# A two-layer network rewritten: weights laid out on the host, layer 0 by head pair and block with the expert precompute dealt between, ALiBi inside the score contraction

## The chip, the cores and the metric

The kernel runs on all 8 cores of one Trainium2 chip, one sequence of 2048 tokens of width 1024 on each; the cores share nothing but the chip. A run's time is the device time of the slowest core in microseconds (us). The arrays that the host hands over, and what it does to their layout, lie outside that time, before and after the change.

## The reference

Four blocks, each on a layer norm of the running state and added to it:

```
x = x + ssd_attention(LN(x))   # in_proj 1024 -> 3*1024 + 16, causal conv of 4 taps, 16 heads of 64,
                               # chunks of 64 tokens: decayed scores inside a chunk, a running state
                               # (64 x 64 per head) between chunks, a norm, out_proj 1024 -> 1024
x = x + moe(LN(x))             # 8 experts without a nonlinearity: h = x w_in[e].T ; y += gate_e * (h w_out[e].T)
                               # hidden 4096, the gates of the two best experts, zero for the others
x = x + attention(LN(x))       # 16 heads of 64, scores / 8 - slope_h * |q - k| (ALiBi), softmax, Wout
x = x + ffn(LN(x))             # U1 (1024 x 256), V1 (256 x 4096), gelu, U2 (4096 x 256), V2 (256 x 1024)
```

Since an expert has no nonlinearity, `w_in[e].T @ w_out[e].T` is one 1024 x 1024 matrix. Both kernels first multiply out these eight matrices (the expert precompute: 4096 matmuls of 128 x 128 by 128 x 512) and then apply each to all tokens (2048 matmuls). Matmuls are in bf16 with f32 sums; the state is f32.

## The kernel before, in words

Every stage is a set of hand-written instruction streams, one for each engine, with semaphores; the stages follow one another, and little of one overlaps the next. The whole state (`xres`, 2048 x 1024 f32) stays in SBUF, and so do the transposed normalised tokens (`lnT`).

1. Weight preparation (`emit_l0_weightprep`, L983): in_proj and out_proj are loaded as f32 blocks, transposed on TensorE against an identity (L1022), evicted and written to DRAM as `ipT` and `opT`, one 128-row block after the other. Then layer norm 0: statistics over all 16 token tiles, then 16 normalisations and transposes (L266, L279, L347, L362, L372).
2. The decay tables: chains of scans, exponentials and 16-partition products on VectorE and ScalarE, 64 tokens at a time (L1121 to L1307).
3. Layer 0 proper, four blocks of 512 tokens. In each, one after the other: 24 column tiles of in_proj (L1439), for each of which SyncE loads its 256 KB of `ipT` anew (four buffers, L1396); 24 convolutions, as matmuls against diagonals built on VectorE (L1453, L1644); transposes (L1467); eight chunks of 64 tokens for all 16 heads (L1486 to L1527); out_proj (L1561). Beside it GpSimd's queue copies `w_out` to a bf16 copy in DRAM (`wo_bf`, L1771), paced by the progress of layer 0.
4. Expert precompute: the state is spilled to DRAM, `w_in` is loaded with a cast into the state's place (`mo_win`, 4 MB bf16 a load, L1827), `wo_bf` is transposed by DMA 128 columns at a time (`mo_woT`, 256 loads, L1845), TensorE multiplies (L1880), the products go to DRAM (`weT`). Then the state is restored, and the apply runs (L2079, evictions L2094 to L2103).
5. QKV, attention, Wout, FFN. A score tile is two matmuls, q k and slope times a table of distances (L790, L794); ScalarE takes the exponential of 512 columns at a time (L826); the weighted sum has 65 stationary columns, of which the last is ones (L800). The FFN alternates V1, gelu and U2 (L491, L512, L501 and L503).

The inner loop of the scores, in which two PSUM banks take turns, is

```
L788  eng.wait_ge(s_ex.h, e0 + g - 1)          # the exponential of tile g-2 has left the bank
L790  eng.matmul(ps, KT[...], QZ[...])          # q k
L794  eng.matmul(ps, diag_slope[...], toep[...])# slope * distance
      ...
L800  eng.matmul(pv, Vtm[...], eS[:, (g-1)%2])  # after the exponential of tile g-1
```

## Time and profile before

| | |
|---|---|
| three runs | 4697.5, 4715.69 and 4729.36 us, median 4715.69 |
| profiled execution, slowest core | span 4697.1 us (the fastest run shown is 4697.5 us, 0.4 us more) |
| cores | 4614.9 to 4697.1 us, mean granted TensorE clock 0.830 to 0.837 |
| TensorE busy | 3264.0 us (69%), 15,667 matmuls |
| VectorE / ScalarE / GpSimd busy | 1169.6 / 1095.6 / 64.8 us |
| DMA | 362 MB moved, mean 77 GB/s |
| chain that ended last | PE 47%, DMA 22%, SyncE's queue 10%, ACT 8%, DVE 5% |

In the profile PE is TensorE, PEld its weight load, DVE VectorE, ACT ScalarE, POOL GpSimd and SP SyncE. A matmul's own duration overlaps that of the next one, so the pitch of a row of matmuls is read from a group's length over its count. PEclk is the granted TensorE clock as a share of its upper level, 2.4 GHz; 0.5 is the lower level, 1.2 GHz. An "idle before" in brackets names who released the engine.

### The profile page before, as it was taken

How to read it: one execution, taken by the hardware profiler on the slowest of the kernel's cores; microseconds unless marked ns; L12 is line 12 of the kernel's file. 1: busy time of each engine (PE TensorE's matmuls, PEld its weight loads, DVE VectorE, ACT ScalarE, POOL GpSimd, SP SyncE). 2: the span in 40 equal slices, each digit the busy share in tenths (PEclk: the TensorE clock that was granted, in tenths of full speed). 3: DMA queues.
4: the chain of work that ended last, by engine and by line, in shares of the span. 5: the costliest groups of instructions: out<-in, count | busy, mean ns of one | idle time of the engine just before them, and what ended most of it. 6: DMA issues, size and time to landing. Idle time of an engine off the chain costs nothing.

```text
span 4697.1 us, 44289 instructions; the slowest of 8 cores (4614.9 to 4697.1 us)
## 1 busy us (share of the span) xinstructions
PE 3264.0 (69%) x15667; PEld 1443.7 (31%) x15667; DVE 1169.6 (25%) x1649; ACT 1095.6 (23%) x1770; POOL 64.8 (1%) x103
## 2 busy tenths in 40 slices
PE   2422553725445397897777789996888888888787
PEld 2310221402213143343333344443333333333232
DVE  1450320504216000000000043333044333323311
ACT  0320111101112000000000010013136666665163
POOL 0000000000000000000000000000000000000000
PEclk7556766667675698998888989997999999999889
DMA  7409658285582979777788310003200000000211
GB/s 204 106 12 112 95 68 115 39 119 90 72 125 77 148 126 161 127 131 133 121 151 144 125 55 36 36 19 99 36 0 1 1 1 1 1 1 28 76 23 72
DMA packets 487954, 362.44 MB, mean 77 GB/s; under 512 B 412543, under 2 KB 434220, under 8 KB 483780
## 3 DMA queue, kind: packets, MB, share of 16 engines
q0 software_dynamic: 50336, 147.92, 22.9%
q1 hardware_dynamic: 423556, 178.07, 16.6%
q10 hardware_dynamic: 13856, 33.63, 2.5%
q8 instruction: 138, 2.26, 0.2%
q14 instruction: 68, 0.56, 0.0%
HBM read 389.96 MB, written 117.47 MB: 108 GB/s over the span
## 4 chain that ended last, share of the span: by engine, by line
PE 47%; DMA 22%; SPq 10%; ACT 8%; DVE 5%; issue 5%; DVEq 1%; ACTq 1%; POOLq 0%
DMA l_ipw<-ipT 11%; SPq L1845 9%; DMA mo_woT<-wo_bf 6%; PE psumW L2079 6%; PE psumW L1880 6%; ACT at_eS L826 6%; PE psumW L800 3%; PE psumS L2079 3%; PE psumS L1880 3%; PE psumS L790 2%; PE psumS L794 2%; DMA ipT<-l_wev 2%; PE psumW L1453 2%; PE psumW L1439 1%; PE psumW L1561 1%
## 5 line engine op out<-in xcount | busy, mean ns | idle before, releaser
L1880 PE MATMUL psumW<-mo_woT,mo_win 128*128 128x512 bf16 x2752 | 622.2, 388 | 207.8 <-DMA mo_woT<-wo_bf 142.0
L826 ACT ACTIVATE at_eS<-psumS 128x512 bf16<-128x512 f32 x896 | 527.9, 597 | 329.4 <-PE psumS L794 306.9
L1880 PEld LDWEIGHTS psumW<-mo_woT,mo_win 128*128 128x128 bf16 x2752 | 272.9, 99 | 550.2 <-issue 238.2
L800 PE MATMUL psumW<-at_eS,at_Vtm 128*65 128x512 bf16 x832 | 318.0, 382 | 120.5 <-ACT at_eS L826 118.3
L790 PE MATMUL psumS<-at_QZ,at_KT 128*128 128x512 bf16 x896 | 344.6, 385 | 1.8 <-DVE at_QZ L848 1.8
L794 PE MATMUL psumS<-toep,diag_slope 128*128 128x512 bf16 x896 | 344.0, 384 | 0.0
L1880 PE MATMUL psumS<-mo_woT,mo_win 128*128 128x512 bf16 x1344 | 302.9, 384 | 54.0 <-DMA mo_woT<-wo_bf 53.8
L1439 PE MATMUL psumW<-lnT,l_ipw 128*128 128x512 bf16 x384 | 102.8, 425 | 301.3 <-DMA l_ipw<-ipT 292.5
L2079 PE MATMUL psumW<-mo_weT,lnT 128*128 128x512 bf16 x1376 | 306.1, 381 | 0.0
L800 PEld LDWEIGHTS psumW<-at_eS,at_Vtm 128*65 128x65 bf16 x832 | 90.2, 108 | 439.0 <-issue 430.1
L860 DVE RECIPROCAL at_inv<-psumW 1x512 f32<-1x512 f32 x64 | 214.5, 3352 | 9.7 <-PE psumW L805 7.7
L1896 ACT ACTIVATE mo_Wacc<-psumW 128x1024 f32<-128x1024 f32 x43 | 44.0, 1024 | 729.5 <-PE psumW L1880 729.5
L1929 DVE TENSOR_TENSOR mo_wev<-psumW,mo_Wacc 128x1024 bf16<-128x1024 f32 x43 | 52.7, 1225 | 642.1 <-PE psumW L1880 636.4
L1439 PE MATMUL psumS<-lnT,l_ipw 128*128 128x512 bf16 x384 | 97.5, 410 | 146.9 <-DMA l_ipw<-ipT 144.8
L1880 PEld LDWEIGHTS psumS<-mo_woT,mo_win 128*128 128x128 bf16 x1344 | 132.6, 99 | 217.3 <-issue 62.7
L266 ACT ACTIVATE scratch_sq<-xres 128x1024 f32<-128x1024 f32 x64 | 67.6, 1056 | 516.6 <-DVE xres L2094 412.1
L867 DVE TENSOR_TENSOR at_OT<-at_Osc,psumW 64x512 bf16<-64x512 bf16 x64 | 43.5, 680 | 575.3 <-PE psumW L779 561.6
L2079 PEld LDWEIGHTS psumW<-mo_weT,lnT 128*128 128x128 bf16 x1376 | 135.1, 98 | 163.8 <-issue 2.8
L2094 DVE SCALAR_TENSOR_TENSOR xres<-psumW,mo_gates,xres 128x1024 f32<-128x1024 f32 x86 | 110.4, 1284 | 178.6 <-PE psumW L2079 178.4
L2079 PE MATMUL psumS<-mo_weT,lnT 128*128 128x512 bf16 x672 | 151.9, 379 | 0.0
L1439 PEld LDWEIGHTS psumW<-lnT,l_ipw 128*128 128x128 bf16 x384 | 39.7, 107 | 363.0 <-issue 331.6
L1022 PE MATMUL psumW<-identf,l_wraw 128*128 128x128 f32 (+1 forms) x264 | 62.2, 415 | 123.2 <-DVE l_wev L1035 80.5
(218 smaller groups left out, 3175.1 us busy)
## 6 DMA issues: line engine op xcount, KB each, us to landing
...
mo_win<-w_in POOLq DMA_DIRECT2D x16, 4096.0 KB, 34.0
l_ipw<-ipT SPq DMA_DIRECT2D x96, 256.0 KB, 7.0
weT<-mo_wev ACTq DMA_DIRECT2D x64, 256.0 KB, 7.3
mo_weT<-weT SPq DMA_DIRECT2D x8, 2048.0 KB, 8.6
...
```

The lines of the kernel that those rows point to most:

```text
L266: ins = eng.activation(sq[:, :], xres[:, i, :], AF.Square, accum_out=s2[:, i:i + 1])
L790: eng.matmul(ps[:, :], KT[:, h // 2, kt * 128:(kt + 1) * 128], QZ[:, q % 2, :], start=True, stop=False)
L794: ins = eng.matmul(ps[:, :], bufs["diag_slope"][:, h, :], bufs["toep"][:, off:off + 512], start=False, stop=True)
L800: ins = eng.matmul(pv, Vtm[:, KQ[i - 1], h, 0:65], eS[:, (g - 1) % 2, :], start=(i == 1), stop=False)
L826: ins = eng.activation(eS[:, g % 2, :], ps[:, :], AF.Exp)
L860: ins = eng.reciprocal(inv[0:1, q % 2, :], pv[64:65, :])
L1439: ins = eng.matmul(ps, wbuf[:, u % 2, dt, :], lnT[:, dt, b * 512:(b + 1) * 512], start=(dt == 0), stop=(dt == ND - 1))
L1453: ins = eng.matmul(ps, dgb[:, k, :], xio[:, ct, k:k + 512], start=(k == 0), stop=(k == 3))
L1845: eng.dma_start(out=woT[:, fs, :], in_=wo_bf[e][:, fs * 128:(fs + 1) * 128], transpose=True).then_inc(s_wTh[half].h, 16)
L1880: ins = eng.matmul(out, win[:, fg, dt * 128:(dt + 1) * 128], woT[:, fg, nh * 512:(nh + 1) * 512], start=(fs == 0), stop=(fs == 15))
L2079: ins = eng.matmul(out, lnT[:, dt, tt * 128:(tt + 1) * 128], weT[:, e % 2, dt, half * 512:(half + 1) * 512], start=(dt == 0), stop=(dt == ...
L2094: ins = eng.scalar_tensor_tensor(xres[:, tt, :], pW[sel][:, :], bufs["mo_gates"][:, tt, e:e + 1], xres[:, tt, :], ALU.mult, ALU.add)
```

## The change

The program is written anew on top of a small recorder (`Prog`): the kernel calls operations in one order, each is appended to its engine's stream, and waits are derived from the SBUF cells, PSUM banks and DRAM keys that it reads and writes. An engine works through its stream in the order of the calls.

- **Weights.** The host hands over all weights in the layout that TensorE wants. The preparation stage, `ipT`, `opT`, the `wo_bf` copy and the transposing DMAs are gone. All casts to bf16 happen in GpSimd's loads.
- **Expert precompute.** It is cut into 32 chunks (a quarter of one expert's hidden width) of 16 units. A unit is 8 matmuls of 512 columns and one eviction, into `acc` on ScalarE for a first quarter, on VectorE with an addition otherwise. A chunk's 4 MB of bf16 come in four loads of 1 MB, two chunk buffers; the load of chunk c+2 is called after the last unit of chunk c. In `w_in` a partition now reads four neighbouring rows (16 KB), and the next partition's rows lie 128 KB further. `fill(us)` deals units out: one for each 1.75 us of debt.
- **Layer norm** goes tile by tile (`ln_tile`): two `bn_stats`, an aggregation, root on ScalarE, reciprocal, normalisation, then `tr_tile`: 8 transposes and one eviction.
- **Layer 0** has 32 steps, 8 head pairs by 4 blocks of 512 tokens, in a pipeline of three stages (projection of step i; convolutions, transposes and decay factors of step i-1; scores, the state chain and the output of step i-2), and behind each piece `fill` with 2.2 times its assumed cost. The decay factors are scanned over all 2048 tokens at a time. The state stays out of SBUF in this time; out_proj, residual, second layer norm and gate logits follow as a stage of their own (`a2_...`).
- **Apply.** As before, with the state loaded from DRAM; the V projection, layer norm and transposes of layer 1 run in the last expert's loop.
- **Attention.** The ALiBi term sits in 6 further rows of the contraction (position times slope, split in three bf16 parts), with a correcting matmul of 128 columns on the diagonal tiles. ScalarE takes two key tiles (1024 columns) in one exponential; the denominators come from 64 columns of ones. The Q and K projection of the next head pair is dealt into the loop, 8 matmuls at a time.
- **Closing.** Wout, layer norm and FFN run by blocks of 512 tokens, the next block's Wout and layer norm between the V1 and U2 matmuls of this one.

By the instruction streams, TensorE's matmuls of 512 columns go to 10,784: 4096 expert precompute, 2048 apply, 768 in_proj, 256 convolution, 32 decay logits, 64 decay factors, 256 out_proj, 512 and 256 for Q, K and V, 704 scores, 896 weighted sums, 256 Wout, 640 FFN. Further 384 score pieces add up to 192 of these, and 2,704 others are of 128 columns or fewer. ScalarE has 442 exponentials of 1024 columns and 12 of 512, in place of 896 of 512.

The core of the diff (lines of the same function are not joined; the order is that of the program):

```diff
-            eng.dma_start(out=wraw[0:jw, p % 4, :],
-                          in_=src).then_inc(ld4[p % 4].h, 16)
...
-    def f_blk_dma(eng, wpk=(prep_dep.h, prep_dep.n), wln2=(ln_dep.h, ln_dep.n)):
...
-                eng.dma_start(out=dbuf[:, u % 2],
-                              in_=ipT_dram[:, :, jc * 128:(jc + 1) * 128]
-                              ).then_inc(ipl4[u % 4].h, 16)
...
-    def f_wob(eng):
...
-            eng.dma_start(out=wo_bf[e][r * 128:(r + 1) * 128, :],
-                          in_=waps["w_out"][e][r * 128:(r + 1) * 128, :]
-                          ).then_inc(wob[k % 2].h, 16)
...
-    def f_trans(eng, wx=(x_dep.h, x_dep.n), m0=pmm0):
...
-                    eng.dma_start(out=woT[:, fs, :],
-                                  in_=wo_bf[e][:, fs * 128:(fs + 1) * 128],
-                                  transpose=True).then_inc(s_wTh[half].h, 16)
...
-    def f_spill(eng, wx=(x_dep.h, x_dep.n)):
-        eng.wait_ge(wx[0], wx[1])
-        eng.dma_start(out=spill_ap, in_=xres[:]).then_inc(s_msp.h, 16)
-    P.y(f_spill)
...
-                eng.matmul(ps[:, :], KT[:, h // 2, kt * 128:(kt + 1) * 128],
-                           QZ[:, q % 2, :],
-                           start=True, stop=False)
-                off = qc * 512 - kt * 128 + 1920
-                ins = eng.matmul(ps[:, :], bufs["diag_slope"][:, h, :],
-                                 bufs["toep"][:, off:off + 512],
-                                 start=False, stop=True)
...
+    main = ip[:3072].reshape(3, 8, 128, 8, 128)
+    w["ipw"] = f(main.transpose(1, 4, 0, 3, 2))
...
+    w["w_outT"] = f(inputs["L0_ffn_w_out"].transpose(0, 2, 1))
...
+    def load_chunk(c):
+        e, q = divmod(c, 4)
+        for half in range(2):
+            sl = slice(half * 4, half * 4 + 4)
+            for buf, nm in ((win, "w_in"), (wot, "w_outT")):
+                src = H[nm][e].rearrange("(p a) d -> p a d", p=128)[:, q * 8 + half * 4:q * 8 + half * 4 + 4, :]
+                P.dma("pool", buf[c % 2][:, sl, :], src)
...
+    def pre_unit():
+        u = pre["u"]
+        if u >= n_units:
+            return False
+        pre["u"] += 1
+        c, r = divmod(u, 16)
+        e, q = divmod(c, 4)
+        dt, oh = divmod(r, 2)
+        pre_load(c + 1)
+        b = 6 + u % 2
+        osl = slice(oh * 512, oh * 512 + 512)
+        P.mm(bk(b), [(win[c % 2][:, a, dt * 128:(dt + 1) * 128], wot[c % 2][:, a, osl],
+                      dict(start=(a == 0), stop=(a == 7))) for a in range(8)])
+        if q == 0:
+            P.act(acc[:, dt, osl], bk(b))
+        elif q < 3:
+            P.tt(acc[:, dt, osl], bk(b), acc[:, dt, osl], ALU.add)
+        else:
+            P.tt(wev[dt % 2][:, osl], bk(b), acc[:, dt, osl], ALU.add)
+            if oh == 1:
+                P.dma("sp", H["weT"][e][:, dt, :], wev[dt % 2][:], dw=[("weT", e, dt)])
+        if r == 15:
+            pre_load(c + 3)
...
+    def fill(us):
+        pre["debt"] += us
+        while pre["debt"] >= 1.75:
+            pre["debt"] -= 1.75
+            if not pre_unit():
+                break
...
+    def ln_tile(src, dst):
+        k = st_n[0] % 4
+        st_n[0] += 1
+        s6 = st[:, k, 0:12]
+        mv = st[:, k, 12:14]
+        rs = st[:, k, 14:15]
+        nb = st[:, k, 15:16]
+        for i in range(2):
+            P.op("dve", lambda e, i=i: e.bn_stats(s6[:, i * 6:i * 6 + 6], src[:, i * 512:i * 512 + 512]),
+                 [s6[:, i * 6:i * 6 + 6]], [src[:, i * 512:i * 512 + 512]])
+        P.op("dve", lambda e: e.bn_aggr(mv, s6), [mv], [s6])
+        P.ts(rs, mv[:, 1:2], 1e-5, None, ALU.add, None)
+        P.act(rs, rs, AF.Sqrt)
+        P.recip(rs, rs)
+        P.stt(nb, mv[:, 0:1], -1.0, rs, ALU.mult, ALU.mult)
+        P.act(dst, src, AF.Identity, bias=nb, scale=rs)
...
+    P.tt(SE[:], SE[:], cmn[:], ALU.mult)
+    P.tt(c3(Bw), c3(F), cumAL[:, 0:32].unsqueeze(2).broadcast_to([16, 32, 64]), ALU.mult)
+    P.tt(SE[:], SE[:], Bw[:], ALU.add)
+    P.recip(SE[:], SE[:])
+    P.tt(cmn[:], cmn[:], SE[:], ALU.mult)
+    P.tt(c3(F), c3(F), expcm[:, 0:32].unsqueeze(2).broadcast_to([16, 32, 64]), ALU.mult)
+    P.tt(F[:], F[:], SE[:], ALU.mult)
+    for i, src in ((0, cmn), (1, F)):
+        P.copy(tab[0:16, i, :], src[:])
...
+        for c in range(8):
+            def f(c=c):
+                cg = tb * 8 + c
+                par = (c % 2) * 64
+                if cg > 0:
+                    P.tt(Rb[n][:, c, :], bk(4)[:, 0:128], blk[:], ALU.mult)
+                if cg < 31:
+                    P.mms([(bk(4)[:, 0:128], Bt[n][par:par + 64, c // 2, :], Oe[n][par:par + 64, c // 2, :],
+                            dict(start=(cg == 0), stop=True, tile_position=(par, 0)))])
...
+    for i in range(NI + 2):
+        bulk = (s1(i) if i < NI else []) + (s23(i - 1) if 1 <= i <= NI else [])
+        chain, y = (s45(i - 2) if i >= 2 else ([], None))
+        while bulk or chain:
+            for lst in (chain, bulk):
+                if lst:
+                    f, cost = lst.pop(0)
+                    f()
+                    fill(cost * ratio)
+        if y:
+            y[0]()
+            fill(y[1] * ratio)
...
+    def we_first():
+        pre["we"] = True
+        load_we(0)
+        load_we(1)
+        P.dma("pool", wv[:], H["wv"])
...
+    def apply(e, t):
+        s = slot[0] % 3
+        slot[0] += 1
+        q = []
+        for k in range(8):
+            for hf in range(2):
+                q.append((bk(2 * s + hf), lnT[:, k, t * 128:(t + 1) * 128],
+                          weT[e % 2][:, k, hf * 512:hf * 512 + 512], dict(start=(k == 0), stop=(k == 7))))
+        P.mms(q)
+        for hf in range(2):
+            sl = slice(hf * 512, hf * 512 + 512)
+            P.stt(xres[:, t, sl], bk(2 * s + hf), gates[:, t, e:e + 1], xres[:, t, sl], ALU.mult, ALU.add)
...
+    def l1_v(t):
+        for hf in range(2):
+            P.mm(bk(6 + hf), [(lnT[:, k, t * 128:(t + 1) * 128], wv[:, k, hf * 512:hf * 512 + 512],
+                               dict(start=(k == 0), stop=(k == 7))) for k in range(8)])
+            vv = V[:, t, hf * 4:hf * 4 + 4, :].rearrange("p a (c d) -> p a c d", c=3)[:, :, 0:3:2, :]
+            P.tt(vv, bk(6 + hf).rearrange("p (a c d) -> p a c d", a=4, c=2),
+                 bvb[:, hf * 512:hf * 512 + 512].rearrange("p (a c d) -> p a c d", a=4, c=2), ALU.add)
...
+    def qk_block(h, qc, kt, ob):
+        par, n = h % 2, (h // 2) % 2
+        Q, Kp, Kf = QK[n][par * 3:par * 3 + 3]
+        rows = slice(0, 70) if par == 0 else slice(0, 128)
+        ks = slice(kt * 128, kt * 128 + 128)
+        rel = kt - qc * 4
+        q = []
+        def piece(c0, c1, K, stop=True):
+            q.append((ob[:, c0:c1], K[rows, ks], Q[rows, qc * 512 + c0:qc * 512 + c1],
+                      dict(start=True, stop=stop)))
+        if rel < 0:
+            piece(0, 512, Kp)
+        elif rel > 3:
+            piece(0, 512, Kf)
+        else:
+            d0 = rel * 128
+            if d0 > 0:
+                piece(0, d0, Kf)
+            piece(d0, 512, Kp, False)
+            q.append((ob[:, d0:d0 + 128], sdiag[:, h, :], relu2[:], dict(start=False, stop=True)))
+        return q
...
+        every = max(1, len(todo) // 9)
+        for ti, (h, qc, kts, first, last) in enumerate(todo):
+            s = grp[0] % 2
+            eb = eS[grp[0] % 4]
+            grp[0] += 1
+            q = []
+            for j, kt in enumerate(kts):
+                q += qk_block(h, qc, kt, bk(2 * s + j))
+            P.mms(q)
+            w = 512 * len(kts)
+            P.act(eb[:, 0:w], bk2(2 * s)[:, 0:w], AF.Exp)
+            if first:
+                pvn[0] += 1
...
+            def pv(h=h, qc=qc, kts=kts, first=first, last=last, eb=eb, pb=pb, rb=rc[pvn[0] % 2]):
+                par = h % 2
+                P.mms([(bk(pb), V[:, kt, h // 2, par * 64:par * 64 + 128], eb[:, j * 512:j * 512 + 512],
+                        dict(start=(first and j == 0), stop=(last and j == len(kts) - 1)))
+                       for j, kt in enumerate(kts)])
+                if last:
+                    a = slice(par * 64, par * 64 + 64)
...
+            pend.append(pv)
+            flush(1)
+            if nxt and ti % every == every - 1:
+                nxt.pop(0)()
...
+    def wout(t):
+        for hf in range(2):
+            sl = slice(hf * 512, hf * 512 + 512)
+            P.mm(bk(hf), [(OT[:, k, t * 128:(t + 1) * 128], Wo[:, k, sl], dict(start=(k == 0), stop=(k == 7)))
+                          for k in range(8)])
+            P.tt(x3t(t)[:, sl], bk(hf), x3t(t)[:, sl], ALU.add)
+        ln_tile(x3t(t)[:], lnb[t % 2][:])
+        P.tt(x3t(t)[:], x3t(t)[:], b2b[:], ALU.add, eng="pool")
...
+        def v1(fs):
+            P.mm(bk(4 + fs % 2), [(V1[:, r, fs * 128:(fs + 1) * 128], PT[n][:, r, :],
+                                   dict(start=(r == 0), stop=(r == 1))) for r in range(2)])
+            P.act(Hs[fs % 4][:], bk(4 + fs % 2), AF.Gelu_apprx_tanh, bias=b1[:, fs:fs + 1])
+        def u2(fs):
+            P.mms([(bk(6 + r), U2[:, fs, r * 128:(r + 1) * 128], Hs[fs % 4][:], dict(start=(fs == 0), stop=(fs == 31)))```

**TensorE in layer 0.** Before, of a block (`l_ipw` the loaded in_proj tile, `l_diag` the diagonals, the middle tiles left out here repeat the first two):

```order
L1439 MATMUL psumS<-lnT,l_ipw 128x512 x16
L1439 MATMUL psumW<-lnT,l_ipw_73 128x512 x16
L1439 MATMUL psumS<-lnT,l_ipw 128x512 x16
L1439 MATMUL psumW<-lnT,l_ipw_73 128x512 x16
L1453 MATMUL psumW<-l_xio,l_diag 128x512 x4
L1453 MATMUL psumW<-l_xio,l_diag_85 128x512 x4
```

Of the change, in a middle step (`win` and `wot` are the expert chunks, `Oe` and `Bt` feed the state chain, `xio` and `dg` the convolution):

```order
L253 MATMUL pair<-lnT,ipw_114 128x512 x8
L253 MATMUL pair<-wot_67,win_65 128x512 x16
L253 MATMUL pair<-Oe_103,Bt_105 128x128
L253 MATMUL pair<-lnT,ipw_114 128x512 x8
L253 MATMUL pair<-wot_67,win_65 128x512 x16
L253 MATMUL pair<-Oe_103,Bt_105 128x128
L253 MATMUL pair<-lnT,ipw_114 128x512 x8
L253 MATMUL pair<-wot_67,win_65 128x512 x24
L253 MATMUL pair<-Oe_103,Bt_105 128x128
L253 MATMUL pair<-xio_96,dg_116 128x512 x4
```

One to three units of the precompute (8, 16 or 24 matmuls) now stand between the pieces of layer 0, which ran alone. At the end of a step, however, the pieces stand close, here with two link matmuls of the state chain and no unit between them (`tab`, `c_sel` spread the decay factors):

```order
L253 MATMUL pair<-Oe_104,Bt_106 128x128
L253 MATMUL pair<-wot_67,win_65 128x512 x8
L253 MATMUL pair<-tab,c_sel 128x512
L253 MATMUL pair<-Oe_104,Bt_106 128x128
L253 MATMUL pair<-tab,c_sel 128x512
L260 MATMUL pair<-c_ident,Bc_99 128x128 x4
L253 MATMUL pair<-wot_67,win_65 128x512 x8
```

**TensorE in attention.** Before (`at_QZ`, `at_KT` q k; `toep`, `diag_slope` the distances; `at_eS`, `at_Vtm` the weighted sum):

```order
L794 MATMUL psumS<-toep,diag_slope 128x512
L800 MATMUL psumW<-at_eS,at_Vtm 65x512
L790 MATMUL psumS<-at_QZ,at_KT 128x512
L794 MATMUL psumS<-toep,diag_slope 128x512
L800 MATMUL psumW<-at_eS,at_Vtm 65x512
```

Of the change, away from the diagonal:

```order
L253 MATMUL pair<-QK_137,QK_139 128x512 x2
L253 MATMUL pair<-eS_153,V 128x512 x2
L253 MATMUL pair<-QK_137,QK_139 128x512 x2
L253 MATMUL pair<-eS_154,V 128x512 x2
L253 MATMUL pair<-lnT,wqk_150 128x512 x8
L253 MATMUL pair<-QK_137,QK_139 128x512 x2
L253 MATMUL pair<-eS_151,V 128x512 x2
```

Two key tiles make one group, the distance matmul is gone, and after every seventh group of a full head pair 8 projection matmuls are dealt in.

**ScalarE in the closing.** Before, a layer norm stood ahead of 32 gelus without a break. Of the change (`c_st` the root, `lnb` the normalisation, `Hs` the gelus):

```order
L274 ACTIVATE Hs_183<-pair,c_b_56 128x512
L274 ACTIVATE c_st<-c_st 128x1
L274 ACTIVATE lnb_61<-x_170,c_st 128x1024
L274 ACTIVATE Hs_184<-pair,c_b_56 128x512
L274 ACTIVATE Hs_185<-pair,c_b_56 128x512
```

In three of the four blocks, four such pairs of a root and a normalisation now stand between gelus, 12 in all.

## Rows read from the trace of the kernel before

**Rows 1.** Windows by stage: length, busy time of each engine, PEclk, DMA.

```profile
core 2: us, PE busy (x) PEld busy (x) DVE busy (x) ACT busy (x) POOL busy (x), PEclk, DMA share, GB/s
0.00:346.00 346.00, 100.53 (x504) 75.77 (x505) 136.69 (x348) 62.23 (x123) 0.87 (x5) 0.59 0.41 106
346.00:1505.00 1159.00, 554.35 (x3827) 282.64 (x3825) 313.42 (x552) 151.60 (x240) 31.50 (x64) 0.68 0.63 86
1505.00:2677.00 1172.00, 911.29 (x4096) 405.56 (x4096) 98.24 (x108) 86.70 (x119) 18.86 (x17) 0.88 0.76 136
...
2734.00:3183.00 449.00, 444.10 (x2048) 200.69 (x2046) 176.88 (x190) 19.88 (x34) 1.51 (x3) 0.99 0.09 33
3183.00:3400.00 217.00, 166.45 (x765) 73.11 (x766) 39.18 (x55) 59.57 (x82) 6.20 (x7) 0.85 0.29 64
3400.00:4336.00 936.00, 789.76 (x3008) 293.16 (x3005) 312.49 (x274) 557.56 (x958) 0.00 (x0) 0.99 0.00 1
4336.00:4697.00 361.00, 276.30 (x1161) 95.85 (x1159) 78.46 (x93) 138.54 (x199) 5.89 (x7) 0.86 0.23 65
```

**Rows 2.** What TensorE waited for at L1439: us in total, times.

```profile
  DMA l_ipw<-ipT: 437.3, 26
```

**Rows 3.** Waits of TensorE, longest first: total us, times, longest.

```profile
PE psumW L1880 <- DMA mo_woT<-wo_bf: 142.0, 9, 27.6
```

**Rows 4.** Chain in order of time, in the apply: start us, us.

```profile
2746.44 6.91 PE psumW L2079 x32
```

**Rows 5.** DMA issues: queue, count, KB each, median us to landing.

```profile
mo_win<-w_in POOLq DMA_DIRECT2D x16, 4096.0 KB, 34.0
weT<-mo_wev ACTq DMA_DIRECT2D x64, 256.0 KB, 7.3
mo_weT<-weT SPq DMA_DIRECT2D x8, 2048.0 KB, 8.6
```

**Rows 6.** The tile `mo_win`, its loads.

```profile
DMA to landing us min/median/max: 28.9/34.0/62.7
```

**Rows 7.** Timeline of the last layer norm: start us, us, instruction.

```profile
4463.73 1.28 ACT L303 ACT_TABLE_LOAD   x1 [17.87 <-DVEq L296]
4465.36 0.25 DVE L311 RECIPROCAL stats<-stats 128x16 f32<-128x16 f32 x1 [1.74 <-ACTq L304]
4466.24 4.87 ACT L347 ACTIVATE ln_tm<-xres,stats 128x1024 bf16<-128x1024 f32 x4 [1.00 <-DVEq L316]
4467.63 2.14 PE L362 MATMUL psumT<-ident,ln_tm 128*128 128x128 bf16 x16 [23.86 <-ACT ln_tm L347]
4468.75 0.69 DVE L372 COPY lnT<-psumT 128x1024 bf16<-128x1024 bf16 x1 [2.63 <-PE psumT L362]
```

**Rows 8.** Groups by line: busy us, mean ns | idle before.

```profile
L279 DVE TENSOR_REDUCE stats<-xres 128x1 f32<-128x1024 f32 x64 | 72.4, 1209 | 0.1
L1274 DVE RECIPROCAL l_B<-l_B 16x2048 f32<-16x2048 f32 x1 | 12.9, 12941 | 0.1
L1276 DVE TENSOR_TENSOR l_B<-l_B,l_B 16x2048 f32<-16x2048 f32 x1 | 2.3, 2279 | 0.1
L1896 ACT ACTIVATE mo_Wacc<-psumW 128x1024 f32<-128x1024 f32 x43 | 44.0, 1024 | 729.5 <-PE psumW L1880 729.5
L512 ACT ACT_TABLE_LOAD x1 | 1.3, 1283 | 0.8 <-PE psumS L491 0.8
```

**Rows 9.** Timeline of layer 0, a TensorE pair behind a VectorE step.

```profile
513.16 1.89 PE L1453 MATMUL psumW<-l_xio,l_diag 128*128 128x512 bf16 x8 [1.05 <-DVE l_diag L1644]
```

**Rows 10.** Timeline of the attention loop, TensorE and ScalarE.

```profile
3799.77 1.24 ACT L826 ACTIVATE at_eS<-psumS 128x512 bf16<-128x512 f32 x2 [0.46 <-PE psumS L794]
3800.94 0.38 PE L794 MATMUL psumS<-toep,diag_slope 128*128 128x512 bf16 x1
3801.16 0.38 PE L800 MATMUL psumW<-at_eS,at_Vtm 128*65 128x512 bf16 x1
3801.47 1.24 ACT L826 ACTIVATE at_eS<-psumS 128x512 bf16<-128x512 f32 x2 [0.46 <-PE psumS L794]
```

More of the change, by code:

```diff
@@ new lines, in _mark @@
+    def _mark(self, s, i, outs, ins):
+        for ap in ins:
+            r = self.region(ap)
+            if r[0] == "ps":
+                self.ps_i[s, r[1], r[2]:r[3]] = i
+            else:
+                self.rd_i[s, r[2]:r[3], r[1]] = i
+        for ap in outs:
+            r = self.region(ap)
+            if r[0] == "ps":
+                self.ps_i[s, r[1], r[2]:r[3]] = i
+            else:
+                self.wr_s[r[2]:r[3], r[1]] = s
+                self.wr_i[r[2]:r[3], r[1]] = i
```

2951 lines of the change are left out of this document (911 added, 2040 removed).

## The prediction

> **What bounds the kernel now.** I read the windows by stage first, since the mean over the program hides four different limits [rows 1]. The reader is to see two kinds of stage. In the apply (2734 to 3183) and the attention (3400 to 4336) TensorE is busy or nearly so and its granted clock is 0.99, the upper level. In the others it idles, and its clock is 0.59 in the opening 346 us, 0.68 in layer 0 and 0.88 in the precompute. Then the waits: in layer 0 TensorE waits 437 us for the in_proj tiles [rows 2]; in the precompute its longest entry is a wait for the transposed `w_out`, 142 us [rows 3]. Last the pitch of a dense row of matmuls: 32 in 6.91 us, 0.216 us for 512 columns [rows 4]. At that pitch the precompute's 4096 matmuls are 885 us of its 1172, and layer 0's in_proj and convolutions (1152) 249 us of 1159. So half of these 2331 us are not matmul pitch but waits for weights that an earlier step wrote to DRAM, and steps that stand one after the other.
>
> **The sum.** The profiled execution (4697.1 us) is the basis. At 0.216 us, the change's 10,784 matmuls of 512 columns are 2329 us, and the score pieces that equal 192 more are 41. A matmul of 128 columns or fewer costs between 0.054 us (0.216 by columns) and 0.134 (16 transposes in 2.14 us at the lower clock, [rows 7]); each loads fresh weights, as those do, but at the upper clock, so I take 0.10: 270 us for 2,704. TensorE's floor is 2640 us. What comes on top stands in nine terms.
>
> 1. *Layer norm 0, 110 us.* Tile after tile, since VectorE evicts tile t before it starts on t+1. One tile: statistics 1.21 (the reduction of as many elements, [rows 8]), five small steps of 0.25, normalisation 1.22 (4.87 over 4), 8 transposes 1.07, eviction 0.69 [rows 7], and six hand-offs of 0.15 (an exponential's end at 3801.01 to the next matmul's start at 3801.16, [rows 10]): 6.4 us, 16 times 102, and 8 us for the first tile.
> 2. *Decay tables with 45 units, 135 us.* The logits' 32 matmuls at the lower clock 14; 45 units of 8 x 0.216 = 1.73 us are 78; 15 for transposes and a wait for the third chunk. Then VectorE has a reciprocal of 12.9 us and nine steps of 2.28 [rows 8], some 33 us, before the evictions of units called after them; TensorE has two free banks and a few projections to go on with: 28 us of stall.
> 3. *Layer 0 with 467 units, 1320 us.* Units 807; 1088 matmuls of 512 columns 235; 1776 small ones 178. A TensorE step that needs VectorE's answer waits 1.05 us [rows 9] unless other matmuls stand between. Most have units between them; the order shows three at the end of a step that have not: 3 x 32 x 1.05 = 101. The lower bound is none, the upper seven a step (235).
>    The expert loads I cost at nothing. 16 units with their share of layer 0 take 46 us (1320/467 x 16), and a chunk's 4 MB land in 34 [rows 5], or 62.7 for two at a time [rows 6]. The stores of `weT` land in 7.3 us and a buffer has 11.4 (four units). If these covers go, rival C applies.
> 4. *Out_proj, second norm, gate logits, 102 us.* 18 steps, bound by VectorE: two additions of 0.69, 1.21, five of 0.25, the wait for the root 0.5, eviction 0.69, logits and gaps 0.4, together 5.4, against 4.8 on TensorE. And 5 us for the out_proj weights (2 MB, half of 34, behind 9 last units).
> 5. *Gates and loads, 18 us.* 15 small steps in a row, 4 us; the first expert matrix 8.6 us [rows 5]; the state's first tiles share the DMA with it.
> 6. *Apply, V and third norm, 516 us.* 7 x 16 tiles of 3.46 are 387, 16 tiles with V and 8 transposes (7.75) 124, and 5. The layer norm of before between these stages lies under the last expert.
> 7. *First Q and K projection, 20 us.* 64 matmuls 14, its load 6.
> 8. *Attention, 625 us.* Two PSUM buffers, so a group's scores wait for the exponential two groups back. The ring before: exponential 0.62, hand-off 0.15, weighted sum 0.216, two matmuls 0.216 and 0.38 (the last with its drain), hand-off 0.15, together 1.73; the rows give 3799.77 to 3801.47, 1.70 for two tiles [rows 10]. After: 1.02 for 1024 columns (the eviction of that size, [rows 8]), 0.15, two weighted sums 0.43, two scores 0.216 and 0.38, 0.15: 2.35 for two groups. 454 groups of 1.18 are 535. The diagonal corrections add 13. The 56 projection pieces of 1.73 break into the ring, where TensorE has 0.35 us of slack: 77. Bounds of that: 0 to 97.
> 9. *Closing, 297 us.* 896 matmuls 193, transposes 13. The first four tiles run at the pace of the layer norm: 15 more. Each of the 12 norms between gelus holds ScalarE from the root on: 2.7 us until VectorE has the variance, table load 1.28 [rows 8], root 0.25, VectorE's two steps 0.8, normalisation 1.22, table load 1.28: 7.5, of which TensorE covers two V1 and two U2 steps, 1.73. 5.7 each, 68. If root and gelu shared a table it would be 3.2. The end, eviction and store, 8.
>
> The sum is 110 + 135 + 1320 + 102 + 18 + 516 + 20 + 625 + 297 = 3143 us, against 4697. Where the time goes: weight preparation and opening 346 become 110 and part of the 135; layer 0 and precompute, 2331, become 1422 and the rest of the 135; attention 936 to 645, with Q and K inside it. What is late next is TensorE itself, 84% of the span. The median of the runs is 0.4% above the profiled execution; I forecast 3150 us.
>
> **Rivals.**
>
> *A, the hand-offs of layer 0 are not covered (8%).* A step has 19 evictions that some later matmul needs. If the 16 that I count as covered cost 1.05 each, that is 16 x 32 x 1.05 = 538 us, 3690. For it: VectorE is in order, and a chain step queues behind a unit's eviction. Against it: 1.73 to 5.2 us of matmuls stand between, and VectorE's load is about 14 us in a step of 41.
>
> *B, the granted clock does not hold (10%).* The change is dense for some 2900 us where before it was for 449 and 936. At the precompute's 0.88 [rows 1] TensorE's 2640 us grow by 0.99/0.88, 330 us: 3480. For it: the precompute, also of dense matmuls, has 0.88. Against it: its lower clock goes with idle time, and the apply's 2048 matmuls in 449 us stay at 0.99. The Trainium skill's page "TensorE: Matmul & The Clock Gate" (Part 1, the peak-current limiter) says more: that with three or more busy cores on a die dense matmuls run at 13/16. This trace does not agree, with 0.99 in the apply; by that rule the sum would be nearer 3700.
>
> *C, the expert loads become the bound (6%).* The source is now 16 KB a partition at a distance of 128 KB, which no row shows. At the longest landing, 62.7 us a chunk and not 46, 29 chunks cost 17 each: 3630. For it: the DMA share was 0.76 in the precompute with transposes [rows 1]. Against it: fewer, longer pieces, and less other traffic.
>
> *D, slower than before (2%).* The same place, from a price: a chunk would have to take more than 46 + (4716 - 3150)/29 = 100 us, 4 MB of bf16 at 42 GB/s. At 110 us a chunk the sum is 3150 + 29 x 64 = 5000 us. Nothing in the trace is that slow for a wide load: it takes 1.6 times the longest landing.
>
> My own case, with the sizes of its terms, gets 74%: 2930 (small matmuls at 0.054, half the stalls of term 3, projections hidden, closing 30 less) to 3390 (small matmuls at 0.134, seven hand-offs a step, projections wholly exposed, 24 more in the closing). The range of 80% takes in B too: 2930 to 3490. About 1% is what a measurement of this kernel can tell from no change. Faster by more than that holds in A, B, C and my case and most of what is left, 97%; within 1%, 1%; slower, D, 2%.
>
> **What would show it.** In the changed profile: the last transposes of layer norm 0 end near 110 us; the first in_proj of layer 0 begins near 220, its last step ends near 1560. There TensorE is busy over 85% and PEclk is over 0.95; its waits name VectorE, of about a microsecond each, and hardly any DMA. The attention loop repeats every 2.35 us for two groups of 1024 columns, and ScalarE's exponentials are 1.02 us. The closing takes about 300 us with 24 table loads in it. I am wrong if TensorE waits for `win` or `wot` in layer 0 (C), if PEclk stays under 0.9 in the long dense stretch (B), if waits on VectorE in layer 0 exceed 250 us (A), or if a stage that I gave to TensorE is paced by the tile-by-tile layer norm.

## The result, and the profile after

The changed kernel takes 5950.6 us (median of 4 runs, 5856.8 to 6061.3) against 4715.5 of the kernel before. In some executions of a kernel the cores of one die show a lower granted clock and the time is longer (here 5992.0 and 6061.3 us); the ratio, 1.253 with a 95% interval of 1.241 to 1.266, and the times told below leave these out. The change makes the kernel slower by a quarter, where 3150 us was forecast.

First the windows by stage of the changed kernel (columns as in [rows 1]): opening up to 164 and 310, layer 0 with the units, output projection and gates, apply with V, attention, closing.

```profile
core 7: us, PE busy (x) PEld busy (x) DVE busy (x) ACT busy (x) POOL busy (x), PEclk, DMA share, GB/s
0.00:164.00 164.00, 15.56 (x125) 12.02 (x126) 44.72 (x114) 24.42 (x33) 9.55 (x15) 1.00 0.50 106
164.00:310.00 146.00, 95.57 (x431) 42.53 (x430) 79.94 (x68) 19.23 (x27) 5.73 (x11) 0.81 0.41 65
310.00:2290.00 1980.00, 1460.19 (x6600) 593.62 (x6601) 441.54 (x816) 187.94 (x304) 69.30 (x151) 0.88 0.42 74
2290.00:2465.00 175.00, 98.79 (x512) 43.62 (x512) 68.49 (x174) 25.93 (x35) 7.47 (x2) 0.75 0.45 143
2465.00:3222.00 757.00, 523.61 (x2356) 217.93 (x2357) 236.75 (x386) 22.98 (x31) 35.19 (x15) 0.99 0.11 42
3222.00:5243.00 2021.00, 1071.87 (x2829) 311.68 (x2827) 361.91 (x271) 463.17 (x457) 58.62 (x84) 0.54 0.04 10
5243.00:5855.00 612.00, 358.79 (x1024) 107.46 (x1024) 98.03 (x193) 144.27 (x186) 37.42 (x16) 0.63 0.05 19
```

Every stage is longer than its term in the prediction; the attention most, 2021 us against 645. Behind the first 164 us, in which TensorE has little to do (busy for 16 us, at a clock of 1.00), only the apply has a clock near 1, and there TensorE is busy for 524 of 757 us. Next the waits of TensorE (total us, times, longest), to be held against [rows 2, 3]. Of the names, `eS` is an exponential, `OT` the attention's output, `Rb` the masked product that one step of layer 0's state chain hands to the next, `Hs` a gelu:

```profile
PE pair L253 <- ACT eS L274: 566.4, 448, 2.5
PE pair L253 <- DVE OT L277: 277.6, 63, 4.8
PE pair L253 <- DVE Rb L277: 266.8, 216, 10.3
PE pair L253 <- DVE xres L281: 192.0, 114, 2.0
PE pair L253 <- ACT Hs L274: 174.2, 115, 6.4
...
PE pair L253 <- DVE QK L286: 51.0, 28, 2.7
PE pair L253 <- DVE QK L288: 50.0, 28, 1.9
...
PE pair L253 <- DMA ipw<-ipw: 40.2, 1, 40.2
```

They are hand-offs, for the exponentials one for nearly every group, and hardly a DMA. The expert loads (`win`, `wot`) are not among them; TensorE waited for one once, for 2.7 us. What is odd about these waits shows in the order of time. The attention, TensorE and ScalarE, of after (this answers to [rows 10]):

```profile
3998.71 1.06 PE L253 MATMUL pair<-QK,QK 70*128 70x512 bf16 x2
3999.87 1.03 ACT L274 ACTIVATE eS<-pair 128x1024 bf16<-128x1024 f32 x1 [2.11 <-PE pair L253]
4001.04 1.01 PE L253 MATMUL pair<-eS,V 128*128 128x512 bf16 x2 [1.27 <-ACT eS L274]
4001.84 1.06 PE L253 MATMUL pair<-QK,QK 70*128 70x512 bf16 x2
4003.00 1.03 ACT L274 ACTIVATE eS<-pair 128x1024 bf16<-128x1024 f32 x1 [2.11 <-PE pair L253]
4004.17 1.01 PE L253 MATMUL pair<-eS,V 128*128 128x512 bf16 x2 [1.27 <-ACT eS L274]
```

The code calls the scores of group g (S, the matmuls on `QK`), its exponential, and then the weighted sum of group g-1 (PV, the matmuls on `eS`). The PV at 4001.04 therefore needs the exponential before the one at 3999.87, which had ended some 3 us earlier; yet it starts 0.14 us after the one that just ended. Exponential, PV and S stand in a row, 3.13 us for one group, where 2.35 for two was forecast. The apply shows the same. Tiles go round three pairs of banks, but a tile waits for the eviction of the tile directly before it:

```profile
2900.45 3.61 PE L253 MATMUL pair<-weT,lnT 128*128 128x512 bf16 x16 [1.66 <-DVE xres L281]
2904.17 1.41 DVE L281 SCALAR_TENSOR_TENSOR xres<-pair,c_gates,xres 128x512 f32<-128x512 f32 x2 [3.87 <-PE pair L253]
2905.73 3.61 PE L253 MATMUL pair<-weT,lnT 128*128 128x512 bf16 x16 [1.66 <-DVE xres L281]
```

### The profile page after: what moved, and what is told of

Its sections match the earlier page's. It is cut to its first block, busy times and chain, and to the rows that moved or that the text cites. A ratio compares the mean times of both kernels' runs of the same rounds, so it can differ in the third digit from the quotient of the medians.

```text
span 5855.2 us, 36865 instructions; the slowest of 8 cores (5810.4 to 5855.2 us)
## 1 busy us (share of the span) xinstructions
PE 3624.4 (62%) x13872; PEld 1328.9 (23%) x13872; DVE 1331.4 (23%) x2020; ACT 887.9 (15%) x1073; POOL 223.3 (4%) x294
## 4 chain that ended last, share of the span: by engine, by line
PE 59%; DVE 17%; ACT 12%; issue 7%; DMA 4%; DVEq 0%; ACTq 0%; POOL 0%; SPq 0%; POOLq 0%
PE pair L253 58%; ACT eS L274 8%; DVE rc L300 4%; DVE xres L281 3%; DMA weT<-wev 2%; DVE acc L277 1%; ACT Hs L274 1%; DVE c_st L615 1%; PE pair L260 1%; DVE Rb L277 1%; DVE wev L277 1%; DVE OT L277 1%; DVE QK L286 1%; DVE QK L288 1%; ACT L274 1%
## 5 line engine op out<-in xcount | busy, mean ns | idle before, releaser
L253 PE MATMUL pair<-wot,win 128*128 128x512 bf16 x4096 | 1087.9, 423 | 157.0 <-ACT xio L274 45.9
L253 PE MATMUL pair<-eS,V 128*128 128x512 bf16 x896 | 453.3, 608 | 565.2 <-ACT eS L274 563.8
L274 ACT ACTIVATE eS<-pair 128x1024 bf16<-128x1024 f32 (+1 forms) x454 | 460.4, 1014 | 1517.6 <-PE pair L253 1517.6
L253 PE MATMUL pair<-QK,QK 128*128 128x512 bf16 (+6 forms) x1088 | 467.4, 536 | 346.8 <-DVE OT L277 242.3
L253 PE MATMUL pair<-weT,lnT 128*128 128x512 bf16 x2048 | 465.9, 381 | 223.5 <-DVE xres L281 192.0
L253 PEld LDWEIGHTS pair<-wot,win 128*128 128x128 bf16 x4096 | 417.7, 106 | 748.5 <-issue 409.3
L300 DVE RECIPROCAL rc<-pair 64x512 f32<-64x512 f32 x64 | 214.7, 3355 | 897.7 <-PE pair L253 897.7
L277 DVE TENSOR_TENSOR acc<-pair,acc 128x512 f32<-128x512 f32 x256 | 177.1, 692 | 691.4 <-PE pair L253 691.4
L253 PEld LDWEIGHTS pair<-weT,lnT 128*128 128x128 bf16 x2048 | 191.8, 98 | 496.8 <-issue 286.6
L281 DVE SCALAR_TENSOR_TENSOR xres<-pair,c_gates,xres 128x512 f32<-128x512 f32 x256 | 180.4, 746 | 503.7 <-PE pair L253 499.7
L253 PEld LDWEIGHTS pair<-QK,QK 70*128 70x128 bf16 (+1 forms) x1088 | 138.6, 139 | 623.5 <-issue 619.1
L253 PEld LDWEIGHTS pair<-eS,V 128*128 128x128 bf16 x896 | 62.2, 103 | 879.8 <-issue 879.8
L253 PE MATMUL pair<-lnT,ipw 128*128 128x512 bf16 x768 | 200.5, 408 | 67.9 <-DMA ipw<-ipw 40.2
L253 PE MATMUL pair<-Hs,U 128*128 128x512 bf16 x256 | 118.6, 568 | 179.5 <-ACT Hs L274 162.2
L253 PE MATMUL pair<-lnT,wqk 128*128 128x512 bf16 x512 | 203.1, 570 | 31.2 <-DVE OT L277 30.8
L253 PE MATMUL pair<-Oe,Bt 64*128 64x128 bf16 x248 | 54.4, 219 | 270.1 <-DVE Rb L277 266.2
L277 DVE TENSOR_TENSOR wev<-pair,acc 128x512 bf16<-128x512 f32 x128 | 88.2, 691 | 395.4 <-PE pair L253 331.3
L274 ACT ACT_TABLE_LOAD x32 | 41.1, 1283 | 886.8 <-DVE c_st L286 837.1
L274 ACT ACTIVATE xio<-pair 128x512 bf16<-128x512 f32 x96 | 57.7, 601 | 767.9 <-PE pair L253 744.3
L260 PE MATMUL pair<-c_ident,lnb 128*128 128x128 bf16 x512 | 51.5, 260 | 176.7 <-ACT lnb L274 162.7
L288 DVE TENSOR_SCALAR QK<-pair,c_bqk 64x512 bf16<-64x512 f32 x64 | 48.0, 750 | 427.3 <-PE pair L253 426.7
L274 ACT ACTIVATE Hs<-pair,c_b 128x512 bf16<-128x512 f32 x128 | 87.8, 689 | 302.4 <-PE pair L253 302.2
## 6 DMA issues: line engine op xcount, KB each, us to landing
weT<-wev SPq DMA_DIRECT2D x64, 256.0 KB
weT<-weT SPq DMA_DIRECT2D x8, 2048.0 KB
```

Of the source, the lines that this page charges most:

```text
L253: ins = e.matmul(o, a, b, skip_group_check=True, **kw)
L260: ins = e.transpose(o, i, ident)
L274: self.op("act", lambda e: e.activation(out, in_, func, **kw), [out], ins)
L277: self.op(eng, lambda e: e.tensor_tensor(out, a, b, op), [out], [a, b])
L281: self.op(eng, lambda e: e.scalar_tensor_tensor(out, a, s, b, op0, op1), [out], ins)
L288: self.op(eng, lambda e: e.tensor_scalar(out, a, s1, s2, op0, op1), [out], ins)
```

## What the waits are derived from

The recorder keeps for each PSUM bank the last instruction of each engine, and numbers the banks of a pair by `lookup_mloc(h).addr // 2048`. Printed while the program is built, the four pairs' locations read `addr=0, bank=0`, `addr=0, bank=2`, `addr=0, bank=4`, `addr=0, bank=6`. So in the recorder's table all four pairs are the one at bank 0: eight banks count as two. The buffers on the chip are apart, the waits are not. I call this theory **folded banks**. Its rivals were **queues** (the waits are real: VectorE works in order, and PV runs only one group behind) and **granted clock** (the attention's load itself brings the lower level, rival B).

## Experiments

**1. The banks told apart, everywhere (e1_banks).**

```diff
-        self.geo[h[:].tensor.name] = (self.nc.lookup_mloc(h).addr // 2048, None)
+        self.geo[h[:].tensor.name] = (self.nc.lookup_mloc(h).bank, None)
```

> The changed kernel with one line altered: each PSUM pair is entered in the recorder's table under its own bank (0, 2, 4, 6) instead of under bank 0, so that an instruction waits for the last use of its own bank and no longer for the last use of any bank of the same parity. Nothing is moved or left out. Theory 'folded banks' (the recorder takes the four PSUM pairs for one, so that every engine waits for work on buffers that it doesn't touch, and the clock fell because TensorE stood idle): attention falls from 2003 us to 620 to 800 at a granted clock above 0.9, layer 0 from 1980 to 1320 to 1550, apply from 755 to 516 to 560, the closing stage from 612 to 300 to 400; the total is 3150 to 3650 us. Theory 'queues' (the waits are real: VectorE works in order and a chain step stands behind a unit's eviction, PV runs only one group behind its exponential): layer 0 and attention stay within 5%, total above 5300. Theory 'granted clock' (the attention's load itself brings the clock to its lower level): the waits go, but attention stays near 0.53 and takes 454 groups x 4 matmuls x 0.427 us = 775 us and its projections and diagonal pieces some 300 more, the closing stage keeps its 612; total about 4000.

Measured: 3523.6 and 3528.7 us, against 4675 to 4697 of the kernel before on the same chip. This one line is worth 2333 us of span (5855.2 to 3521.8 in the profiled executions). Layer 0, output projection, apply, attention and closing by windows:

```profile
311.00:1906.00 1595.00, 1311.20 (x6600) 570.58 (x6598) 436.31 (x816) 187.46 (x304) 69.30 (x151) 0.94 0.51 92
1906.00:2011.00 105.00, 70.52 (x512) 35.39 (x512) 65.95 (x174) 25.89 (x35) 7.47 (x2) 0.87 0.83 247
2011.00:2508.00 497.00, 495.84 (x2368) 227.38 (x2369) 234.47 (x387) 22.93 (x31) 35.29 (x15) 1.00 0.17 63
2508.00:3158.00 650.00, 569.88 (x2818) 238.75 (x2816) 357.34 (x268) 446.76 (x457) 58.61 (x84) 1.00 0.12 25
3158.00:3522.00 364.00, 248.83 (x1026) 102.16 (x1024) 101.24 (x194) 142.63 (x186) 37.49 (x16) 0.84 0.11 43
```

The attention fell from 2021 to 650 us, the apply from 757 to 497 with TensorE at work in all of it, the closing from 612 to 364, layer 0 from 1980 to 1595. The total and the attention are within what "folded banks" expected; layer 0 is 45 us above its range and the apply 19 below. The clock is 1.00 in apply and attention. Two exponentials now stand back to back, about 2.3 us a pair, as the ring of the prediction has it:

```profile
2801.74 1.94 ACT L274 ACTIVATE eS<-pair 128x1024 bf16<-128x1024 f32 x2 [1.68 <-PE pair L253]
...
2804.03 2.05 ACT L274 ACTIVATE eS<-pair 128x1024 bf16<-128x1024 f32 x2 [0.35 <-PE pair L253]
...
2806.43 1.94 ACT L274 ACTIVATE eS<-pair 128x1024 bf16<-128x1024 f32 x2 [0.35 <-PE pair L253]
```

**2 and 3. The banks told apart in one stage alone (e2_attn_banks, e3_layer0_banks).** The pairs are entered under their own banks, as in experiment 1; a switch folds the table when it is read, and is off in one stage:

```diff
+                b = r[1]
+                if self.fold:
+                    b = [x for x in range(8) if x % 2 in {y % 2 for y in range(b.start, b.stop)}]
+                blk = self.ps_i[:, b, r[2]:r[3]].reshape(self.ns, -1).max(axis=1)
```

> The changed kernel, with the PSUM pairs told apart in the attention stage alone (first projection to last PV); everywhere else an instruction still waits for any bank of its parity, exactly as in the changed kernel. Folded banks: attention from 2003 us to 620 to 800, all other stages before it within 3%, the total 4550 to 4800. Queues: attention within 5%, total about 5950. Granted clock: attention no shorter than 1075 at a clock below 0.6, total about 5000.

> The changed kernel, with the PSUM pairs told apart in layer 0's loop alone (in_proj, convolutions, chain, y and the units dealt between them). Folded banks: layer 0 from 1980 us to 1320 to 1550, the rest unchanged, total 5250 to 5550. Queues: each chain step still waits 1.1 us for VectorE behind the last unit's eviction (248 steps, 283 us) and layer 0 stays above 1850; total above 5800.

Measured: 4479.1 us with the attention's banks apart, 5481.1 with layer 0's. The attention of the one, and layer 0 of the other:

```profile
3225.00:3868.00 643.00, 553.04 (x2701) 233.69 (x2752) 354.87 (x257) 444.92 (x455) 49.81 (x78) 1.00 0.12 25
```

```profile
310.00:1910.00 1600.00, 1312.58 (x6600) 571.49 (x6599) 436.15 (x816) 187.59 (x304) 69.28 (x151) 0.94 0.52 92
```

The attention alone gives 1378 us, layer 0 alone 380, and each kernel's span falls by the same within 4 us (5855 to 4477 and 5479). So each of these two gains stands by itself. The clock in the attention is 1.00 with the same matmuls, which the theory of the granted clock excludes. The total of experiment 2 is 71 us below the range that I gave (4550 to 4800), which I had reckoned from the median of 5950 and not from the profiled 5857. Layer 0 stays 50 us above what I expected; experiment 5 finds why.

**4. PV two groups behind, waits as they were (e4_flush2).** `flush(1)` becomes `flush(2)`.

> The changed kernel with its waits as they are, but PV two groups behind its exponential instead of one (four exponential buffers were there already). Folded banks: the PV writes a bank that the recorder takes for the one that the running exponential reads, so it waits for that exponential all the same; attention stays within 3% of 2003 us and the total within 2% of 5950. Queues: the lag of one group was too short, PV of the group before the last runs under the exponential, a group takes 1.7 to 2.3 us instead of 3.13, attention 1100 to 1400, total 5000 to 5350.

Measured: 5871.0 us, attention 2018 us (3240 to 5258) at a clock of 0.54. A group still takes 3.13 us, and the PV, now two groups late, still starts 0.15 us after the exponential that just ended:

```profile
4000.78 1.02 ACT L274 ACTIVATE eS<-pair 128x1024 bf16<-128x1024 f32 x1 [2.10 <-PE pair L253]
4001.95 1.01 PE L253 MATMUL pair<-eS,V 128*128 128x512 bf16 x2 [1.26 <-ACT eS L274]
...
4003.91 1.02 ACT L274 ACTIVATE eS<-pair 128x1024 bf16<-128x1024 f32 x1 [2.10 <-PE pair L253]
```

A deeper pipeline in the code was worth nothing, since the wait was not on the data. (This kernel ran once.)

**5. VectorE's order in the chain (e5_rb_early).** With the banks apart, one wait of the rival "queues" was left: TensorE for Rb. Layer 0 of experiment 1, the wait in total and one case of it:

```profile
PE pair L253 <- DVE Rb L277: 248.7, 194, 14.6
...
1003.60 3.62 PE L253 MATMUL pair<-wot,win 128*128 128x512 bf16 x16
...
1007.33 0.69 DVE L277 TENSOR_TENSOR wev<-pair,acc 128x512 bf16<-128x512 f32 x1 [0.97 <-PE pair L253]
1007.93 0.28 DVE L277 TENSOR_TENSOR Rb<-pair,c_blk 128x128 bf16<-128x128 f32 x1
...
1008.36 0.21 PE L253 MATMUL pair<-Oe,Bt 64*128 64x128 bf16 x1 [1.14 <-DVE Rb L277]
1008.51 1.90 PE L253 MATMUL pair<-lnT,ipw 128*128 128x512 bf16 x8
```

```diff
             def f(c=c):
-                if cg > 0:
-                    P.tt(Rb[n][:, c, :], bk(4)[:, 0:128], blk[:], ALU.mult)
                 if cg < 31:
                     P.mms([(bk(4)[:, 0:128], ...)])
+                    P.tt(Rb[(n + (c == 7)) % 2][:, (c + 1) % 8, :], bk(4)[:, 0:128], blk[:], ALU.mult)
```

> The kernel with each PSUM pair under its own bank (3524 us in its profiled run), and in layer 0 the masking of the chain's product into Rb is written directly behind the matmul that makes it, ahead of the expert units that follow, instead of at the next chain step behind them. In the run before, TensorE waited 194 times, 248.7 us together, mostly 1.14 us each, at a chain step for this VectorE instruction. Theory 'order on VectorE' (Rb stood behind the eviction of the unit's product, which can't begin before the unit ends): the waits nearly go, under 40 us are left, layer 0 falls from 1595 to 1350 to 1400 us, the total to 3280 to 3330. Rival 'latency' (the step from matmul over VectorE to matmul takes this time wherever it is written): the waits stay within 20%, the total within 1% of 3524.

Measured: 3290.6 us (3285.8 to 3300.4), 0.699 of the kernel before (0.697 to 0.702). The waits for Rb are 43.9 us (under 40 were expected), layer 0 is 1371 us:

```profile
310.00:1681.00 1371.00, 1258.64 (x6600) 556.65 (x6600) 432.27 (x816) 187.61 (x304) 69.32 (x151) 0.96 0.61 108
...
PE pair L253 <- DVE wev L277: 60.3, 7, 15.9
PE pair L253 <- DVE Rb L277: 43.9, 44, 6.7
```

The 1.14 us was the eviction of the last unit (0.69), which began only when that unit had ended (1003.60 + 3.62 = 1007.22), with Rb's 0.28 and the hand-offs behind it. What is now longest in layer 0 is another wait: for `wev`, the product on its way to DRAM. VectorE waits 16 times, 130.1 us together, until an earlier store of `weT` has landed and its buffer is free, and TensorE then waits for VectorE.

**6. The opening (e6_front).** The three bias instructions (`P.copy(cbo...)` to `P.tt(cbo...)`) move behind the first layer norm, and `ipw` is the first buffer of layer 0's area instead of the last but one. The wait that the first move is to end, in experiment 1:

```profile
62.28 0.68 DVE L291 CAST c_cbo<-cbf 1x1024 bf16<-1x1024 f32 x1 [62.28 <-DMA cbf<-cbo]
```

> The kernel before this one in the list (banks told apart, Rb early) with two more moves at the front. The three VectorE instructions that make the convolution's bias rows, which waited for a 4 KB load to land at 62.3 us with all of the first layer norm behind them, stand after the layer norm; and the in_proj weights' buffers lie where the decay tables are done earliest, so that the first load need not wait for the last table. Theory (both waits are on the chain that ends last): the last layer norm transposes end at 110 to 125 us instead of 164, the wait of 39.7 us for the first in_proj weights is under 5 us, the total falls by a further 70 to 100 us. Rival (the x tiles and constants land late themselves, in the same queues, and the tables set the pace): less than 25 us.

Measured: 3252.0 us (3243.4 to 3258.5), 0.690 of the kernel before (0.687 to 0.693). It is 39 us less, about half of what I expected; the last transposes of the layer norm end at 142 us and not at 110 to 125. Two other waits took the place of those removed. On ScalarE the first root stood behind its own loads; and the in_proj now starts at 250 us in place of 311, but two projections and two units later TensorE waits 29 us for VectorE, which is in the tables (reciprocal 12.94 us and their other steps):

```profile
45.26 1.28 ACT L274 ACT_TABLE_LOAD   x1 [45.26 <-DMA c_cw<-cw]
...
249.98 1.89 PE L253 MATMUL pair<-lnT,ipw 128*128 128x512 bf16 x8 [1.45 <-DMA ipw<-ipw]
...
286.00 7.02 PE L253 MATMUL pair<-wot,win 128*128 128x512 bf16 x24 [28.95 <-DVE acc L277]
```

**7. Work that nobody needs, in the idle time (e7_filler).**

The core of the diff (not shown: the switch of experiments 2 and 3, and the single bank of the Q and K projections):

```diff
             P.act(eb[:, 0:w], bk2(2 * s)[:, 0:w], AF.Exp)
+            P.fold = False
+            P.mms([(bk(7), ident[:], lnT[:, 0, 0:512], dict(start=True, stop=True))] * 5)
+            P.fold = True
```

> The changed kernel with all its waits as they were (all pairs under bank 0), and behind each attention group's S matmuls five more matmuls of 512 columns on constants into a spare bank that nothing reads; they wait for nothing and run while TensorE would stand idle for the exponential (1.27 us a group at 0.54 granted clock). The Q/K projections use one bank instead of two to make room. 2270 matmuls of work that no output needs are added. Theory 'the clock follows TensorE's idle time': the granted clock in attention goes above 0.85, four matmuls of a group take 0.85 us less, a group about 2.3 us in place of 3.13, attention 1300 to 1600 us instead of 2021, so that a kernel with more work is shorter by 400 to 700 us. Rival 'the attention's instructions lower the clock themselves' (with the banks told apart it was something else that raised it): the clock stays below 0.65 and the added work makes attention 2000 to 2700 us.

Measured: 5645.4 us, some 210 less than the profiled 5856.8 of the changed kernel, with 2270 matmuls more in it. The attention is 1712 us at a clock of 0.89; a full group takes 2.29 us (the added matmuls are those on `c_ident`; this kernel's lines stand five further down):

```profile
3320.00:5032.00 1712.00, 1237.21 (x5067) 482.07 (x5065) 358.77 (x263) 460.66 (x455) 53.72 (x81) 0.89 0.04 9
```

```profile
4006.17 1.24 PE L258 MATMUL pair<-lnT,c_ident 128*128 128x512 bf16 x5
4006.43 1.02 ACT L279 ACTIVATE eS<-pair 128x1024 bf16<-128x1024 f32 x1 [4.92 <-PE pair L258]
4007.59 0.59 PE L258 MATMUL pair<-eS,V 128*128 128x512 bf16 x2 [0.18 <-ACT eS L279]
4008.02 0.60 PE L258 MATMUL pair<-QK,QK 70*128 70x512 bf16 x2
4008.46 1.24 PE L258 MATMUL pair<-lnT,c_ident 128*128 128x512 bf16 x5
```

The clock and the group are as expected; the stage and the total are not. The kernel is shorter by 211 us, or by 286 in the median of cores 0 to 3 (5828.2 to 5542.7), since core 6, the slowest, came to its attention some 100 us later than the changed kernel's slowest core; 400 to 700 were expected. The stage is 112 us longer than my upper end: I had not counted the waits for OT (268.8 us, 61 times) and for the QK evictions (118 us), which the fold also makes and the filler does not fill. The lower clock in the attention was thus an effect of the waits: at 0.89 and not yet 1.00, filling gives back some 310 us of the 1371 that the attention lost; telling the banks apart gives back all.

**8. The constants' loads (e8_consts).** Eight of ScalarE's loads (`cbo` twice, `cw`, `cb`, `sel`, `relu2`, `bqk`, `b1`) are issued one per tile from the fifth tile of layer norm 0 on. The program gives the loads that ScalarE issues six lanes, and an issue waits until the load before it on its lane has landed.

> The kernel with the banks told apart, Rb early and the front reordered (3256.7 us in its profiled run, first in_proj at 250.0), with eight loads of constants moved: ScalarE issues them one per tile from the fifth tile of the first layer norm on, instead of all ahead of the first normalisation. In the run before, ScalarE's first root waited until 45.3 us for the landing of c_cw, since ScalarE issues its loads in order over six lanes and a seventh waits for an earlier one. Theory (the constants' loads on ScalarE's own queue hold the first layer norm): the first normalisation starts at 8 to 15 us, the last transposes end at 105 to 115 us as the prediction had it, and the total falls by 30 to 38 us to about 3220. Rival (the x tiles themselves pace it, behind the expert loads): the norm takes more than 6.1 us a tile, and the total falls by less than 12 us.

Measured: 3221.8, 3222.6 and 3233.1 us, the median 29 us below that of experiment 6, which ran on another chip; the profiled spans differ by 37 (3256.7 to 3220.0). The first transposes come at 12.8 us, not 48.8, the last at 111.5, and the first in_proj at 219.9. The rival has a small share: five of the 16 tiles waited for their x, 13.9 us together. The 30 us wait for VectorE is still there:

```profile
111.51 1.01 PE L260 MATMUL pair<-c_ident,lnb 128*128 128x128 bf16 x8 [5.07 <-ACT lnb L274]
...
219.86 1.89 PE L253 MATMUL pair<-lnT,ipw 128*128 128x512 bf16 x8 [0.47 <-DMA ipw<-ipw]
...
256.93 6.97 PE L253 MATMUL pair<-wot,win 128*128 128x512 bf16 x24 [30.00 <-DVE acc L277]
```

This version is faster than both kernels, and takes 32% less than the one before (4688 to 4729 us on that chip).

## Why the prediction was wrong

The step that failed is in term 8: "Two PSUM buffers, so a group's scores wait for the exponential two groups back." The program has the two buffers; its waits know of one. The same assumption stands unsaid in terms 3, 4, 6 and 9, where a hand-off costs something only if no other matmuls stand between. Term 8 came to 625 us for a ring of 2.35 us for two groups; the runs showed 3.13 us for one group and 2021 us for terms 7 and 8, and 650 as soon as the waits knew the banks apart. I took from the code which bank a step uses, and took for granted that the recorder told banks apart; the line that numbers them stood in the diff. That the change doesn't do what it says was not among the rivals, and the 2% for slower hung on the expert loads, for which TensorE waited 2.7 us.

With the banks apart, term by term (us; the last column is experiment 8, the first in_proj at 219.9, the other edges by the first matmul of each stage):

| Stage | Predicted | Changed kernel | Banks apart | Experiment 8 |
|---|---|---|---|---|
| opening, terms 1 and 2 | 245 | 310 | 311 | 220 |
| layer 0, term 3 | 1320 | 1980 | 1595 | 1377 |
| terms 4 and 5 | 120 | 175 | 105 | 106 |
| apply, term 6 | 516 | 757 | 497 | 510 |
| terms 7 and 8 | 645 | 2021 | 650 | 637 |
| closing, term 9 | 297 | 612 | 364 | 370 |
| span | 3143 | 5855 | 3522 | 3220 |

The prediction itself had the first in_proj near 220, with the stall of term 2 behind it: by the edges of the table that is 220 for the opening and 1345 for layer 0.

- *Term 1* (110) was near for a tile, 6.1 us where the sum has 6.4, and wrong for the start: VectorE stood until 62.3 us for the 4 KB of `cbo` (experiment 1), and ScalarE until 45.3 for `cw` (experiment 6). I looked at engines and matmuls, and not at which small loads stand ahead of the first tile in an engine's own stream.
- *Term 2*: the 28 us of stall was right in size (30.0 in experiment 8). The wait of 40 for the first `ipw` was not seen: its buffer lies on the last tables.
- *Term 3*: units and matmuls were right in size (TensorE busy 1259 us in experiment 5, 1220 in the sum). The hand-offs, 101, measured 249. Rival A gave the reason word for word, "a chain step queues behind a unit's eviction", and I let a cover of 1.73 to 5.2 us of matmuls speak against it. But it is that cover's own eviction behind which Rb stands: a longer cover would not have helped, and writing Rb ahead of the units did (experiment 5). The term also put the stores of `weT` at nothing, since they landed in 7.3 us and a buffer has 11.4; in experiment 5 VectorE waited 130.1 us for them, up to 19.6 at a time, and TensorE 60.3 for VectorE.
- *Terms 4 to 8* hold within 29 us in total (1281 predicted, 1252 in experiment 1).
- *Term 9* took the upper clock's pitch; at 0.84 TensorE is busy 249 us, not 206, and the waits for `lnb` (the normalised tile), `Hs` and `x` together are 100, where the sum had 83. No run tests this stage by itself.
- *Rival B* did not come: in experiment 1 the clock is 1.00 in apply and attention on eight cores. The Trainium skill's page "TensorE: Matmul & The Clock Gate" (Part 1, the peak-current limiter) would have it at 13/16 there; the trace does not agree.
- *The range* does not add up from its parts: with 0.046 us less or 0.034 more on each of 2,704 small matmuls, my own case would go from about 2860 to 3410, and not from 2930 to 3390. The measured time lies far outside either.
- *What would show it* did its work: a wait on VectorE in layer 0 above 250 us (266.8 for Rb alone), a clock under 0.9 and a ring of 6.26 us for two groups in place of 2.35 all said no. None of them said why; the PV that waits for a younger exponential did.
